# Three edits to a decoder kernel on 8 cores: a causal convolution shared between VectorE and TensorE, attention mixing in four quarters of the array, and expert weights with their own semaphores

## What was changed

1. `wide_attention`: `mixed_of(b, j)` puts head j of sequence b into partitions `side((b + j) % 2)` of bank `MIXES + j`, at columns `b * 224` on. The four products of one c now go to four different quarters. Each `keep_mix` becomes two copies of 64 x 224 instead of one of 64 x 448, on both engines.
2. `capped_experts`: the 16 expert weights go to `ahead`, in the order w1, w2 of expert 0, of expert 1 and so on, with one semaphore for each expert. `normalize` keeps 7 loads, 3 on ScalarE and 4 on SP. `up(n)` on TensorE first waits for its expert's semaphore. The semaphores are cleared after the stage.
3. `sparse_scores` also fills `tap_diag`: for each tap m = 22..55 the identity times the tap's column, 17 of 128 x 128 on GpSimd before `choose` and 17 on ScalarE behind `keep_queries(0)`. In `x2_conv` TensorE adds up 34 products of these matrices with `u` in one bank, while VectorE runs the taps 0..21 in two sums (even taps in y, odd taps in a second tile). Then it adds the second sum and the bank.

```diff
+    half_at = lambda b, j: (b + j) % TB
-    mixed_of = lambda j: g.ps[side(j), MIXES + j, 0:HALF * P].rearrange("p (c q) -> p c q", c=HALF)
+    mixed_of = lambda b, j: g.ps[side(half_at(b, j)), MIXES + j, b * HALF * S:(b + 1) * HALF * S].rearrange(
+        "p (c q) -> p c q", c=HALF)
...
                         for j in range(2):
-                            last = nc.tensor.matmul(mixed_of(j)[:, c, b * S:(b + 1) * S], v[tokens(j), b, HALF * n + c, :],
+                            last = nc.tensor.matmul(mixed_of(b, j)[:, c, :], v[tokens(j), b, HALF * n + c, :],
                                                     pT[tokens(j), HALF * n + c, SIDE * b:SIDE * b + S], start=True, stop=True)
...
-                nc.scalar.copy(half_of(onT, n)[side(0), :, :], mixed_of(0)).then_inc(s["o_kept_0"], 1)
+                for b in range(TB):
+                    last = nc.scalar.copy(half_of(onT, n)[side(0), :, b * S:(b + 1) * S], mixed_of(b, 0))
+                last.then_inc(s["o_kept_0"], 1)
...
-                nc.vector.tensor_copy(half_of(onT, n)[side(1), :, :], mixed_of(1)).then_inc(s["o_kept_1"], 1)
+                for b in range(TB):
+                    last = nc.vector.tensor_copy(half_of(onT, n)[side(1), :, b * S:(b + 1) * S], mixed_of(b, 1))
+                last.then_inc(s["o_kept_1"], 1)
...
                 def up(n):
+                    if jobs[n].arrived is not None:
+                        pe.wait_ge(jobs[n].arrived, 32)
...
+    expert_here = [nc.alloc_semaphore(f"f1_expert_{e}") for e in range(E)]
...
-        (b2[:], w["L1_ffn_eb2"]), (earlier_tiles[:], rows(w["tile_is_earlier"], P)),
-        *[(w1[:, e, :], w["L1_ffn_ew1"][e]) for e in range(E)],
-        *[(w2[:, e, :, :], w["L1_ffn_ew2"][e].rearrange("(c p) d -> p c d", p=128)) for e in range(E)]])
+        (b2[:], w["L1_ffn_eb2"]), (earlier_tiles[:], rows(w["tile_is_earlier"], P))], ahead=[
+        *[load for e in range(E) for load in (
+            (w1[:, e, :], w["L1_ffn_ew1"][e], expert_here[e]),
+            (w2[:, e, :, :], w["L1_ffn_ew2"][e].rearrange("(c p) d -> p c d", p=128), expert_here[e]))]])
...
+    clear(nc, expert_here)
...
+BY_PRODUCT = range(22, S)
...
+            for n, m in enumerate(BY_PRODUCT):
+                if n % 2:
+                    nc.gpsimd.tensor_scalar(tap_diag[:, n, :], g.ident[:], g.taps[:, m:m + 1], None, ALU.mult)
             over_steps(units(choose))
...
             keep_queries(0)
+            for n, m in enumerate(BY_PRODUCT):
+                if n % 2 == 0:
+                    nc.scalar.mul(tap_diag[:, n, :], g.ident[:], g.taps[:, m:m + 1])
             over_steps(units(unit))
...
+        @block.tensor
+        def _(pe):
+            for n, m in enumerate(BY_PRODUCT):
+                last = nc.tensor.matmul(far[:, :, m:S], tap_diag[:, n, :], u3[:, :, 0:S - m], start=(n == 0),
+                                        stop=(m == S - 1), skip_group_check=True)
+            last.then_inc(s["products"], 1)
...
-            link = in_order(dve, s["steps"])
-            u3, y3 = (a[:].rearrange("p (b t) -> p b t", t=S) for a in (uT, yT))
-            link(nc.vector.tensor_scalar(yT[:], uT[:], taps[:, 0:1], None, ALU.mult))
-            for m in range(1, S):
-                link(nc.vector.scalar_tensor_tensor(out=y3[:, :, m:S], in0=u3[:, :, 0:S - m],
-                                                    scalar=taps[:, m:m + 1], in1=y3[:, :, m:S],
-                                                    op0=ALU.mult, op1=ALU.add))
+            sums = (y3, o3)
+            for m in range(2):
+                nc.vector.tensor_scalar(sums[m][:, :, m:S], u3[:, :, 0:S - m], taps[:, m:m + 1], None, ALU.mult)\
+                    .then_inc(s["steps"], 1)
+            for m in range(2, FIRST):
+                dve.wait_ge(s["steps"], m - 1)
+                y = sums[m % 2][:, :, m:S]
+                nc.vector.scalar_tensor_tensor(out=y, in0=u3[:, :, 0:S - m], scalar=taps[:, m:m + 1], in1=y,
+                                               op0=ALU.mult, op1=ALU.add).then_inc(s["steps"], 1)
+            dve.wait_ge(s["steps"], FIRST)
+            nc.vector.tensor_tensor(y3[:, :, 1:S], y3[:, :, 1:S], o3[:, :, 1:S], ALU.add).then_inc(s["steps"], 1)
+            dve.wait_ge(s["steps"], FIRST + 1)
+            dve.wait_ge(s["products"], 1)
+            nc.vector.tensor_tensor(y3[:, :, FIRST:S], y3[:, :, FIRST:S], far[:, :, FIRST:S], ALU.add)\
+                .then_inc(s["steps"], 1)
```

More of the change, by code:

```diff
@@ L83, with __init__ @@
 class Expert:
-    def __init__(self, up, down, out_bias=None, gate=None):
-        self.up, self.down, self.out_bias, self.gate = up, down, out_bias, gate
+    def __init__(self, up, down, out_bias=None, gate=None, arrived=None):
+        self.up, self.down, self.out_bias, self.gate, self.arrived = up, down, out_bias, gate, arrived
 RESTING = []
@@ L1954, in capped_experts @@
     jobs = [Expert([(w1[:, e, m * 128:(m + 1) * 128], b1[:, e, m:m + 1], None) for m in range(FB)],
-                   [w2[:, e, m, :] for m in range(FB)], gate=r.combine[:, :, e]) for e in range(E)]
+                   [w2[:, e, m, :] for m in range(FB)], gate=r.combine[:, :, e], arrived=expert_here[e])
+            for e in range(E)]
     experts(nc, own, "f1", sb, jobs, ACT.Relu, own.x, biases=(r.combine, b2[:], E))
+    clear(nc, expert_here)
 def weigh_two(nc, link, r, E):
@@ L2873, in _, with sparse_scores @@
                        (3, lambda i: measure(i, 1)), (3, deviation))
-def sparse_scores(nc, g, w, sb, name, wqk, mean_T):
+BY_PRODUCT = range(22, S)
+def sparse_scores(nc, g, w, sb, name, wqk, mean_T, tap_diag):
     H, KTOP = 4, 32
@@ L3146, in mod_features @@
     meanT = g.keyT
+    tap_diag = sb("x2_tap_diag", [D, len(BY_PRODUCT), D])
     with ExitStack() as own:
@@ L3173, in _ @@
                     .then_inc(s["kept"], 1)
-        sparse_scores(nc, g, w, part, "x2_top", lambda h: wqk[:, h, :], meanT)
+        sparse_scores(nc, g, w, part, "x2_top", lambda h: wqk[:, h, :], meanT, tap_diag)
     taps = g.taps
@@ L3194, in mod_features @@
     modulate(nc, g, "x2_in", film[:, 0, :, :], film_b, 0, cT, filmT, gate, g.xnT, uT, cols[:, 0:1], cols[:, 1:2])
-    with stage(nc, "x2_conv", "steps") as (block, s):
+    other = sb("x2_otherT", [D, g.N])
+    FIRST = BY_PRODUCT.start
+    by_step = lambda a: a.rearrange("p (b t) -> p b t", t=S)
+    with stage(nc, "x2_conv", "steps", "products") as (block, s):
+        u3, y3, o3 = by_step(uT[:]), by_step(yT[:]), by_step(other[:])
+        far = by_step(g.ps[:, 0, 0:g.N])
+        @block.tensor
[4 more added lines that the diff above has]
+            last.then_inc(s["products"], 1)
```

## What the kernel has to compute

```python
x = x + _L0_attn_ref(_layernorm(x), Wq, Wk, Wv, Wo, bo)       # 16 heads of 64, causal: softmax(q k^T) v, then Wo
x = x + _L1_ffn_ref(_layernorm(x), rw1, ..., eb2)             # router of two layers, 8 experts of 128 -> 512 -> 128,
                                                              # top 2 of 8, at most 512 tokens to an expert
x = x + _L2_xattn_ref(_layernorm(x), ctx, ..., mod_gate)      # top 32 keys of a cross attention give c; film(c) modulates
                                                              # a causal convolution (state-space kernel) along the tokens
```

## Where the time went without the edit

| | us |
|---|---|
| runs shown: lowest, median, highest | 1947.64, 1969.36, 1991.08 (two runs) |
| the profiled execution's own time | 1943.84 |
| its span, slowest core (core 4) | 1942.1 |
| spans of the eight cores | 1917.6 to 1942.1 |
| TensorE, VectorE, ScalarE, GpSimd busy | 83%, 63%, 52%, 36% of the span |

### Profiler output for the unedited kernel

How to read it: one execution, slowest core, us unless ns; L and a number is a source line. 1 busy time by engine, 2 the same in 40 slices (tenths; PEclk the granted TensorE clock), 3 DMA queues, 4 the chain that set the end, 5 groups by cost and what they waited for, 6 DMA issues and landing times. The chain is left out here.

```text
span 1942.1 us, 39954 instructions; the slowest of 8 cores (1917.6 to 1942.1 us)
## 1 busy us (share of the span) xinstructions
PE 1603.5 (83%) x16050; PEld 1286.5 (66%) x16050; DVE 1231.9 (63%) x2581; ACT 1005.4 (52%) x1743; POOL 695.8 (36%) x610
## 2 busy tenths in 40 slices
PE   6999859998899989899999999998676446336686
PEld 2666537766799845899999999898456225323584
DVE  2666667645477756588788788788323399533383
ACT  3654226655688723777777777775232122111462
POOL 4292179855888743322221221221101021112210
PEclk9999879998899989899999999999887566555697
DMA  2000023302121002222212212210300300000400
GB/s 67 2 2 2 15 109 131 119 23 55 50 90 49 20 7 54 78 71 66 69 62 67 68 61 74 61 62 14 94 0 9 84 24 12 1 11 11 103 14 21
DMA packets 49169, 93.82 MB, mean 48 GB/s; under 512 B 12949, under 2 KB 31904, under 8 KB 48986
## 3 DMA queue, kind: packets, MB, share of 16 engines
q1 hardware_dynamic: 37202, 84.83, 13.9%
q10 hardware_dynamic: 11784, 6.45, 1.3%
HBM read 91.06 MB, written 0.20 MB: 47 GB/s over the span
## 5 line engine op out<-in xcount | busy, mean ns | idle before, releaser
L2416 ACT COPY x_sc<-ps 125x448 f32<-125x448 f32 x432 | 228.8, 533 | 148.3 <-PE ps L2278 123.5
L2310 PE MATMUL ps<-x_tok,x_sc 125*64 125x97 f32 x5184 | 261.6, 250 | 18.9 <-ACT x_sc L2421 17.5
L2484 DVE TENSOR_TENSOR x_sc<-x_sc,ps 125x896 f32<-125x896 f32 x216 | 218.7, 1080 | 70.3 <-PE ps L2291 70.3
L2310 PEld LDWEIGHTS ps<-x_tok,x_sc 125*64 125x64 f32 x5184 | 235.7, 138 | 26.9 <-issue 24.9
L2383 POOL TENSOR_TENSOR x_diag<-ident,x_negmax 112x448 fp32r<-112x448 f32 x36 | 33.6, 932 | 487.7 <-DVE x_negmax L2476 487.7
L2421 ACT ACTIVATE x_sc<-x_sc 125x896 f32<-125x896 f32 x216 | 190.2, 948 | 20.7 <-DVE x_sc L2484 20.5
L2276 PE MATMUL ps<-x_q_high,x_k_high 96*125 96x448 f32 x432 | 165.8, 384 | 2.5 <-DVE x_q_low L2459 2.5
L2467 DVE TENSOR_TENSOR x_top<-x_top,x_sc 125x896 f32<-125x896 f32 x144 | 157.3, 1092 | 16.2 <-ACT x_sc L2416 1.5
L1710 POOL TENSOR_TENSOR f_h_low<-f_h,f_h_high 128x448 fp32r<-128x448 f32 x128 | 154.4, 1228 | 34.0 <-ACT f_h_high L1746 32.7
L2278 PE MATMUL ps<-x_q_high,x_k_low 96*125 96x448 f32 x432 | 159.0, 368 | 0.0
L2277 PE MATMUL ps<-x_q_low,x_k_high 96*125 96x448 f32 x432 | 158.9, 368 | 0.0
(11 more groups left out here) (555 smaller groups left out, 3772.7 us busy)
## 6 DMA issues: line engine op xcount, KB each, us to landing
x_tok<-in_ctx SPq DMA_DIRECT2D x36, 568.4 KB
x_kT<-in_ctxT SPq DMA_DIRECT2D x36, 562.5 KB, 4.9
x_raw<-in_ctx SPq DMA_DIRECT2D x32, 568.4 KB
f_gates<-gate_rows SPq DMA_DIRECT2D x8, 896.0 KB, 4.3
f_w<-in_L_ffn_ew SPq DMA_DIRECT2D x12, 256.0 KB, 7.4
f_raw<-in_L_ffn_WfcT SPq DMA_DIRECT2D x10, 256.0 KB, 3.6
f_raw<-in_L_ffn_WprojT SPq DMA_DIRECT2D x10, 256.0 KB, 4.5
x_top_tok<-in_ctx SPq DMA_DIRECT2D x4, 568.4 KB
```

Of the source, the lines that this page charges most:

```text
L2310: last = nc.tensor.matmul(mixed_of[side(j), k, 0:DC + 1], sc[:, n % 2, c, at:at + SIDE], tok[:, n % CONTEXTS, c, :], start=(c == 0 and k = ...
L2416: nc.scalar.copy(sc[:, n % 2, c, 0:R], g.ps[0:LP, c % RING, 0:R]).then_inc(s["copied"], 1)
L2484: nc.vector.tensor_tensor(part, part, under(g.ps[0:LP, SHIFTS, 0:R], CE), ALU.add).then_inc(s["shifted"], 1)
```

## Forecast, written ahead of the run

It took TensorE to bound early `a0` tiles, DMA the normalisation's end and VectorE the convolution. Savings 13.8 + 6 - 0.3 + 9.1 = 28.6 us gave 1915.2 or 1919.0 from two starting times; forecast 1917, range 1900 to 1948.

## On the chip

Change in run time: -1.7%.

| | before | after |
|---|---|---|
| median, us (lowest to highest; runs) | 1959.51 (1938.21 to 2067.57; 10) | 1944.32 (1912.55 to 2080.56; 11) |
| ratio of the compared runs, 95% interval | | 0.9827 (0.9752 to 0.9903) |
| the profiled execution's own time | 1943.84 | 1923.19 |
| its span, slowest core | 1942.1 (core 4) | 1921.4 (core 1) |
| mean span of the eight cores | 1929.1 | 1909.1 |

The account below looks back on a forecast made before the run.

Parts of the forecast that it names:

- the sum of 28.6: Whole kernel: us saved, from 13.8 in `a0`, 6 for expert weights less 0.3 for semaphores, and 9.1 in the convolution.
- The bound in early tiles: Early tiles of `a0`: TensorE is busy all 11.75 us at clock 1.00, so what its stream loses is time won.
- Rival E: `a0`: TensorE loses its full clock in early tiles through small waits, making the kernel slower than before; chance 0.04.
- A mixing call, 0.54 us: `mix` in `a0`: 32 records in four quarters at 17 ns each take 0.54 us, saving 0.53 a call.
- rival D: `mix` in `a0`: quarters overlap less than in `scores`, `a0` saves 6.4 us, time 1924.5; chance 0.08.
- I take 1.0 us for each of the 11 tiles.: Early tiles t = 1..11 of `a0`: each saves 1.0 us, 11.0 in all, VectorE's chain becoming about level with TensorE.
- Late tiles, "0.5 a tile": Four late tiles of `a0`: second `mix` call saves 0.53, longer copy takes 0.15 back; 0.5 a tile, 2.0 in all.
- Expert weights, 6 us: End of the feed-forward's normalisation: no wait for the weights' landing, only for SP's issues; 6 us saved.
- Semaphores, diagonals: Clearing 8 semaphores costs 0.3 us; preparing the diagonals on GpSimd and ScalarE lies under idle time and costs 0.
- Convolution, 9.1 us: Convolution: 68 TensorE records take 11.1 us, half at low clock, beside VectorE's 9.9; stretch falls from 20.75 to 11.65.
- Rival B: Convolution: its products stay at 1.2 GHz, saving 5.6 us instead of 9.1, time 1920.5; chance 0.25.
- The signs: Observations listed beforehand as showing the forecast right or wrong: early-tile, `mix`-call, router-start and convolution times, search times, and engine waits.

Follow-up runs that it names:

- experiments 1 to 4: Kernel before with mixing copies cut in two, then changed kernel regrouped for one copy on both engines, ScalarE alone, VectorE alone: late tiles 10.72, 10.57, 10.72, 10.57 us.
- the repeated run: The changed kernel measured once more, unedited, beside the kernel before: ratio 0.9856 (0.9810 to 0.9901), median 1923.2 us.
- experiment 8: Changed kernel plus ten idle products of 512 columns ahead of the convolution: products 8.44 to 8.47 us, stretch 9.26 us.

## Looking back

### Why the prediction was right, and where it wasn't

The median of 1944.32 lies inside 1900 to 1948, 27 us above the forecast of 1917 and near the top, which was set high for a median like the one shown before. The five lowest times, 1912.6 to 1923.2, lie around 1917. The ratio of 0.9827 lies within 2%, the likeliest of the three classes, but its interval reaches past it (0.9752). The terms came less well than the time, and that they partly make up for each other is luck: in the profiles `a0` gave some 8 us less than its term and the convolution 1.7 more. The order of the parts didn't hold either. `a0` was to give most (13.8) and gave about half of what the convolution did. Against the profiles' 20.0 the sum of 28.6 was 8.6 too high, and the early tiles (11.0 forecast, 5.3 measured) made 5.7 of that.

- **The bound in early tiles.** Right at the start: TensorE's stream set them. Once it was shorter, ScalarE's copy of the keys held it. Rival E didn't come: the clock stayed at 1.00 in them.
- **A mixing call, 0.54 us.** 0.62 measured, 19 ns a record and not 17. For 22 calls that is 1.8 us of the miss. The row of `scores` was the right one to go by, and rival D (0.80) is out.
- **"I take 1.0 us for each of the 11 tiles."** This is the step that failed. It looked for the next limit in one place, VectorE's chain up to `project`, and found it level. That chain was in time. What came was ScalarE's copy of the keys, which the values wait for, and which the longer mixing had covered (0.16), and ScalarE's own pair of copies ahead of it (0.18). With the 0.16 of the calls this makes 0.50. As 0.91 of TensorE's time is left out and 0.34 of it comes back as a wait, 0.56 is won. Tile t = 2, where ScalarE held TensorE already before, lost 0.29. It could be seen in the trace of the kernel before, and would have pointed at ScalarE.
- **Late tiles, "0.5 a tile".** Wrong in sign: 0.45 lost in each at the same clock, 0.12 with the clocks as they were. They go by VectorE's stream, in which the calls' 0.45 us count for nothing and the copies for all. The copies were priced at 0.15 a pair by their length. Across two halves of the partitions a pair costs 0.30 more in a tile (experiments 1 to 4).
- **Expert weights, 6 us.** The mechanism was right, that SP's issues set the end, and the landing drops out. Mean of the cores 4.65, core 1's gap 5.0. The 6 was read from core 4, whose gap of 12.2 was the longest of the eight. What the working didn't see is that the wait has a second price, the clock behind it, 2.3 us of the router's stage. The edit left that in, as the clock was down behind 5 us of waiting as it was behind 9.5.
- **Semaphores, diagonals.** The diagonals cost nothing, as said. The clearing (0.3) wasn't measured by itself.
- **Convolution, 9.1 us.** 10.8 measured, for TensorE as the one that ends last, as said. The term that was mis-sized is the first half at the low clock: 22 records on core 1 and 19 in the mean, not 34. The prices of a record, 0.21 and 0.11, were right. Rival B (1.2 GHz to the end) is out. VectorE's 9.9 were 7.3, which would have moved the split to fewer products.
- **The signs.** Of the four ranges under "Right" one was met, the call of `mix` (0.62). An early tile took 11.18 and not 10.6 to 10.9, the router began 4.98 us behind the copy on core 1 (3.15 to 6.89 over the cores) and not 5 to 7, and the convolution's VectorE instructions spanned 10.45 us and not 11 to 12. The searches kept their time and the last addition waited for TensorE, as said. TensorE did wait in early tiles, but for ScalarE and not for VectorE.

### What to carry to other kernels

Where an engine's stream is shortened, list every wait of that stream behind the cut, not only the one that was tight before, and ask of each what the removed time used to cover. Price two copies in place of one by where they read: here two neighbours from one half of the partitions overlapped, and two from different halves didn't. A tile that already differs from its neighbours, as t = 2 did, shows which engine is next in line. A wait ahead of a stage of matmuls can also cost them their clock (here 2.3 us behind one of 5), so a load that only later stages need is issued later, not merely waited for later.

### What the runs showed of the hardware

- One queue of SP alone moved 2.02 MB in 6 us (337 GB/s) with loads of 256 KB outstanding, and one of SP's issues took 3.0 us to get through, where the median of the 16 is 0.47.
- The same 16 records of the router took 6.2 us behind 0.5 us of idle time, at a granted clock of 1.00 from the start, and 7.7 to 9.9 behind 3 to 7 us, from 0.50 on.
- With ten wide products ahead of the convolution the clock was at 1.00 by its second to fifth record, and then the 68 records without a gap didn't hold it to their end (0.50 from about 1696.5 on core 0). Without the ten it rose by the 16th to 23rd and held.
- On cores 0 and 1 of the changed kernel's profile the granted clock in the router's stage was 0.81, and the stage took 38.9 and 38.5 us instead of some 35. In the repeated run cores 2 and 3 took as long (38.3 and 38.7). Its cause wasn't looked for.
- 64 x 64 products in all four quarters started every 19 ns (`mix`) and 17 ns (`scores`) with 56 moving columns, in two quarters every 33 ns.
- VectorE's two copies of 0.39 us took 0.70 us from one half of the partitions and 0.79 across the halves; on ScalarE the next instruction started 0.47 and 0.60 us behind the pair's start.
- A record of the convolution started 0.11 us behind the one before at 2.4 GHz, with 136 moving columns as with 4 (experiment 8), and 0.21 behind it at 1.2 GHz.
